# Own x tiles first on one DMA queue, and three groups of warm-up transposes on TensorE

## What was changed

The second pair of x moves from ScalarE's queue to SyncE's, right behind the first pair and in front of the weights. The 20 warm-up transposes become 28, with 4 more between the transposes of the two pairs and 12 more between those of the second pair and `ffn_up`.

```diff
-WARM_UP = 20
+WARM_UP = (28, 4, 12)
...
             def _(sp):
-                sp.dma_start(x[:, 0:HT, :], x_dram[:, 0:HT, :]).then_inc(ld.x[0], 16)
+                for m in range(2):
+                    tiles = slice(HT * m, HT * (m + 1))
+                    sp.dma_start(x[:, tiles, :], x_dram[:, tiles, :]).then_inc(ld.x[m], 16)
                 for i, (c0, c1) in enumerate(GU_PIECES):
                     sp.dma_start(gu_raw[:, :, c0:c1], gu_in[:, :, c0:c1]).then_inc(ld.gu[i], 16)
...
             def _(act):
-                act.dma_start(x[:, HT:CT, :], x_dram[:, HT:CT, :]).then_inc(ld.x[1], 16)
                 act.dma_start(scales[:, :, :], scales_in).then_inc(ld.scale, 16)
...
+                def keep_warm(turns):
+                    for _ in range(turns):
+                        pe.transpose(bank[7][:, 0:P], ident[:, :], ident[:, :])
+
                 pe.wait_ge(pr.ident, 1)
-                for _ in range(WARM_UP):
-                    pe.transpose(bank[7][:, 0:P], ident[:, :], ident[:, :])
+                keep_warm(WARM_UP[0])
                 norm_transpose(pe, 0)
+                keep_warm(WARM_UP[1])
                 norm_transpose(pe, 1)
+                keep_warm(WARM_UP[2])
```

## The program it belongs to

```python
x = L0_attn_hidden_states                       # (4, 1024, 256)
x = x + 0.5 * ffn(layernorm(x))
x = x + attention(layernorm(x))                 # softmax(q k^T / sqrt(192)) v, rope on 64 of 192
x = x + 0.5 * ffn(layernorm(x))
def ffn(x):
    g = (x @ gate_w.T) * gate_s
    u = (x @ up_w.T) * up_s
    return ((silu(g) * u) @ down_w.T) * down_s
```

## Where the time went without the edit

| what | value |
|---|---|
| time, median of 3 runs | 341.56 us (340.79 to 341.61) |
| time of the profiled execution | 341.53 us |
| its span, slowest core (core 1) | 339.7 us (the cores: 337.6 to 339.7) |
| TensorE busy | 322.5 us, 95% |
| VectorE, ScalarE, GpSimd busy | 255.3, 229.0, 227.1 us |
| first pair of x in use on core 1 / core 5 | from 5.89 us / from 4.01 us |
| granted TensorE clock, core 1, 4 to 8 us | 1.00 |
| 8 to 10 us | 0.84 |
| 10 to 16 us | 0.50 |
| 16 to 18 us | 0.95 |
| 32 to 340 us | 0.99 |

### One profiled run, no edit

The page is one execution under the profiler, slowest core; times in us unless marked ns, Lnnn a source line. Parts: engine busy times, 40 slices in busy tenths (PEclk is TensorE's granted clock), DMA queues, the critical chain, the costliest instruction groups (busy, mean ns, idle before and its releaser), DMA issues.

```text
span 339.7 us, 5644 instructions; the slowest of 8 cores (337.6 to 339.7 us)
## 1 busy us (share of the span) xinstructions
PE 322.5 (95%) x1860; PEld 257.9 (76%) x1860; DVE 255.3 (75%) x422; ACT 229.0 (67%) x422; POOL 227.1 (67%) x207
## 2 busy tenths in 40 slices
PE   5899999999699999999999999999998989989996
PEld 4876889897357787787787777877876767768986
DVE  2476978788978797787878878878899957675632
ACT  2447623524478888887887988788878778856342
POOL 2553854673458987887887788878888577533513
PEclk9599999999899999999999999999999999999999
DMA  6999100000000000000000000000000000000000
GB/s 169 323 337 331 41 0 2 16 1 2 1 0 2 0 0 3 0 2 16 0 3 1 1 2 1 2 0 0 2 1 0 3 0 0 3 0 3 0 33 31
DMA packets 4748, 11.37 MB, mean 33 GB/s; under 512 B 624, under 2 KB 3568, under 8 KB 4080
## 3 DMA queue, kind: packets, MB, share of 16 engines
q1 hardware_dynamic: 4160, 10.62, 9.9%
q10 hardware_dynamic: 560, 0.40, 0.4%
HBM read 10.43 MB, written 0.52 MB: 32 GB/s over the span
## 4 chain that ended last, share of the span: by engine, by line
PE 77%; DVE 8%; POOL 6%; issue 5%; ACT 3%; DMA 2%; DVEq 0%; POOLq 0%; ACTq 0%
PE s_pair L1567 21%; PE pre_bank L1517 8%; PE pair L1584 7%; PE pair L1494 6%; PE pair L577 5%; PE pair L1596 4%; PE pre_bank L577 4%; PE bank L1630 3%; PE bank L593 3%; POOL odd_lows L831 2%; PE pre_bank L666 2%; PE s_pair L666 2%; PE bank L1607 2%; DMA x<-in_x 2%; POOL even_lows L831 1%
## 5 line engine op out<-in xcount | busy, mean ns | idle before, releaser
L1064 ACT ACTIVATE prob<-s_pair,raise_p 128x512 f32<-128x512 f32 x128 | 87.6, 686 | 32.8 <-PE s_pair L1567 28.8
L831 POOL TENSOR_TENSOR odd_lows<-prob,p_hi 128x512 f16<-128x512 f32 x53 | 72.9, 1389 | 24.8 <-ACT p_hi L1076 21.0
L831 POOL TENSOR_TENSOR even_lows<-prob,p_hi 128x512 f16<-128x512 f32 x53 | 72.9, 1386 | 21.1 <-ACT p_hi L1076 15.2
L1312 DVE TENSOR_REDUCE mx<-pre_bank 128x1 f32<-128x1024 f32 x58 | 70.8, 1221 | 18.3 <-PE pre_bank L1517 17.8
L1076 ACT ACTIVATE p_hi<-prob 128x512 fp32r<-128x512 f32 x120 | 75.4, 628 | 0.0
L1567 PE MATMUL s_pair<-q_hi,kst_lo 128*128 128x512 f32 x128 | 51.9, 405 | 0.4 <-issue 0.2
L1567 PE MATMUL s_pair<-q_hi,kst_hi 128*128 128x512 f32 x128 | 50.2, 392 | 0.0
L1567 PE MATMUL s_pair<-q_lo,kst_hi 128*128 128x512 f32 x128 | 50.1, 391 | 0.0
L1584 PE MATMUL pair<-p_hi,vst 128*128 128x512 f32 x128 | 40.1, 395 | 1.0 <-DVE p_hi L1346 1.0
L1517 PE MATMUL pre_bank<-kst_hi,q_hi 128*128 128x512 f32 x116 | 38.0, 409 | 3.1 <-DVE mx L1312 3.0
L1517 PEld LDWEIGHTS pre_bank<-kst_hi,q_hi 128*128 128x128 f32 x116 | 20.6, 191 | 14.0 <-issue 6.8
(11 more groups left out here) (239 smaller groups left out, 779.7 us busy)
## 6 DMA issues: line engine op xcount, KB each, us to landing
qn_raw<-in_qn SPq DMA_DIRECT2D x2, 1024.0 KB, 15.4
ow_raw<-in_ow SPq DMA_DIRECT2D x1, 2048.0 KB, 20.1
kvu<-in_kvu SPq DMA_DIRECT2D x1, 1024.0 KB, 11.0
qp_raw<-in_qp SPq DMA_DIRECT2D x1, 1024.0 KB, 21.5
dn_raw<-in_dn SPq DMA_DIRECT2D x1, 768.0 KB, 14.5
gu_raw<-in_gu SPq DMA_DIRECT2D x2, 256.0 KB, 6.3
gu_raw<-in_gu SPq DMA_DIRECT2D x1, 512.0 KB, 7.6
x<-in_x SPq DMA_DIRECT2D x1, 512.0 KB, 22.8
```

The source lines that it names most:

```text
L831: vec.tensor_tensor(p_lo[n % 2][:, kt, :], prob[:, kt % PROB_BUFS, :], f32(p_hi[:, kt % SPLIT_BUFS, :]), ALU.subtract).then_inc(done, 1)
L1064: nc.scalar.activation(prob[:, kt % PROB_BUFS, :], S_BANK[kt % 2], ACT.Exp, bias=raise_p[:, :], scale=SCALE).then_inc(at.e, 1)
L1312: nc.vector.reduce_max(mx[n % 2][:, b:b + 1], maxima_bank(n, b), AX).then_inc(at.mx, 1)
```

## Forecast, written ahead of the run

Bound on the slowest core by the chain from x landing through normalise, transpose and split to 24 matmuls mostly at 1.2 GHz; -2.25 + 0.6 - 0.2 = -1.85 us takes 341.56 to about 339.8 us, range 338.8 to 341.6.

## Timing with the edit

Change in run time: -0.44%.

The change made the kernel faster: 340.12 us (median of 7 runs) against 341.61 us for the kernel before in the same comparison, ratio 0.9956, 95% interval 0.9942 to 0.9969. In a later comparison it was 340.23 against 341.33 us, ratio 0.9967, interval 0.9955 to 0.9980. The forecast of 339.8 us was 0.3 us too low.

What follows compares the result with a forecast made beforehand.

Steps and rivals of the forecast that it cites:

- The term for the matmuls: Before the first matmul stage: 24 matmuls of 256 columns go from 5.15 to about 2.9 us at 2.4 GHz, -2.25 us.
- The strongest way to the other side: TensorE idles before the first transposes, some core's clock falls, 12 fillers cost 2.6 us: about 343.3 us; slower given 0.14.
- The 28 were taken as free: At the start: the 28 warm-ups end before the first transposes at 8.89 us, so they cost nothing.
- The fillers: Before the first matmuls: the 4 cost almost nothing, the 12 take 1.3 us and end 0.6 us late, +0.6 us.
- x was taken to land 0.2 us earlier: Loads at the start: x tiles in front of the queue may land 0 to 0.5 us earlier, taken as -0.2 us.
- What is won here reaches the end: From first 512-column matmul to end: 323.4 us on core 1, 323.7 on core 4, so later slack absorbs the shift.
- the forecast's sum: Core 1, before the first matmul stage: -2.25 + 0.6 - 0.2 = -1.85 us, a little less on other cores.

## Looking back

### Why the prediction was right

The main cause of the measured outcome, 341.61 to 340.12 us, is that the longer warm-up brings TensorE to the 2.4 GHz level on every core and holds it there for the first 24 matmuls. They took 3.93 to 5.15 us before and 2.95 us on every core after. With 28 warm-ups and nothing else of the change, the mean span of the cores fell from 338.46 to 337.12 us, exactly as with the whole change on the same chip. With the queue move alone (the second pair of x right behind the first on SyncE's queue) it fell by 0.1 us, and the time did not move (ratio 0.9993, interval 0.9972 to 1.0015). So without the longer warm-up no gain was seen. How much of the slowest core's 1.5 us the longer warm-up gives by itself stays open: with it alone the ratio was 0.9988 (0.9973 to 1.0002), with it and the fillers but not the queue move 0.9982 (0.9959 to 1.0004), while with it and the queue move it was 0.9956, 0.9960 and 0.9967, all with intervals below 1.

- The term for the matmuls, -2.25 us on the slowest core from 5.15 to 2.9 us, was right: 5.15 became 2.96 us on that core, and 2.94 to 2.96 us on the others.
- The strongest way to the other side was that the clock falls in the idle time between the 28 warm-ups and the real transposes. That did not happen: with 28 warm-ups all eight cores of all six profiles showed 2.95 us, also where TensorE then waited and nothing filled the waits.
- The 28 were taken as free, since they end before the real transposes begin. So it was on the cores where x comes late. Where x came early they held the transposes up by as much as 0.9 us: on one core, with the queue move and no fillers, x was in use from 3.68 us, the warm-ups took 6.2 us, and the transposes began only directly behind them, at 7.56 us. On most cores they began 3.0 us behind x, which would be 6.7 us here.
- The fillers (4 and 12 more dummy transposes between the real ones and the matmuls) were put at +0.6 us. From the first real transposes to the first matmul it took 2.72 us with them against 2.30 us on core 1 before, so +0.4 us; the step was a little too large. What neither the forecast nor its range used is that the fillers bring nothing: 28 warm-ups with the queue move and no fillers gave ratio 0.9960, the change 0.9956.
- x was taken to land 0.2 us earlier. In the profiles x was in use from 4.98 us at the latest after, 5.89 us before, and over three profiles with two queues the mean core used it from 4.65 us, over five with one queue from 4.06 us, so the step was under-sized. Not all of it reached the matmuls, because two things came later: the weights' first piece was in use from 7.4 us instead of 6.9 us (means of the same profiles), so on some cores ScalarE split the weights where it should have split the transposes, and the second pair of x, now behind the first, sometimes came late (6.01 us against 3.94 us for the first, on one core). With 28 warm-ups and no fillers the first matmul began at 9.92 us with one queue and at 9.84 us with two, on the mean core; with the fillers at 10.24 and 9.86 us with one and 10.46 with two; with 20 warm-ups at 9.73 and 10.20 us. So the profiles show a gain of up to 0.6 us or none, and whether it reaches the time stays open, as said above.
- "What is won here reaches the end" held as a slope: 2.62 us of extra delay at this place (24 more fillers) made the mean span 2.7 to 2.8 us longer. It failed as a whole. The slowest arrival at the first 512-column matmul moved by 2.7 us, more than the 1.85 us of the forecast's sum. But core 3, the slowest of the changed kernel, took 324.8 us from there to the end, where no core of the profile before took more than 323.8. It lost 1.43 us in the first attention scores, which it ran in part with a granted clock of 0.50. The mean core lost too: from its first 512-column matmul to the end it took 323.5 us before and 323.8 to 324.9 us in the six profiles with 28 warm-ups, where 15 of 48 cores had such slow scores, against 1 of 16 with 20 warm-ups. It doesn't need an earlier start: with the 2.62 us of extra delay 3 of 8 cores had them too. What brings it about was not tested.

That the number came out within 0.3 us is therefore partly luck: the arrival moved some 0.8 us more than the sum had it, and a loss of over 1 us behind it, which the sum didn't have, took that back.

With 28 warm-ups, which began at 1.5 us on every core, TensorE needed 4.7 to 6.2 us for them, by the core; at 6.2 us nearly all of them ran at the low pace of 0.22 us each. With 20 warm-ups some cores stayed at the low pace until 14 us, and others had reached the high one by their real transposes and lost it again in the waits behind them. The Trainium skill, TensorE: Matmul & The Clock Gate, section "What's actually happening", says that the low clock is the default state and activity releases it, and that the point of transition varies. The traces agree with both.

The first pair of x came 0.6 us earlier and the weights 0.5 us later (means of five profiles with one queue against three with two) when the second pair of x was taken out of the other queue and put in front of the weights. The Trainium skill, DMA: Bandwidth & Descriptors, section "Issuing engines are not separate DMA queues", says that transfers started by different engines run on the same DMA engines and interleave. The earlier first pair fits that; the later weights would also follow from their new place in the queue.

### What to carry to other kernels

When a short stage comes right after a wait, compare its matmul step (start to start) with the same shape later in the kernel; if it is twice as long, try work that keeps TensorE busy ahead of that stage. Eight more dummy transposes were enough here and took 1.3 us off the mean core, where reordering the loads alone took 0.1 us. Reordering loads on shared DMA engines moves the wait to whatever now stands behind: check the tile that was overtaken and the engine that serves both. In a kernel on many cores judge a change at the start by the mean span of all cores as well as by the slowest core, since a later loss of clock on one core can hide a gain that all of them have. The metric is still the slowest core's, and a gain of the mean is not yet a gain of it.

### What the runs showed of the hardware

A granted clock of 1.00 at the start of a trace is no proof of the high level. On core 0 of the kernel before it stands at 1.00 from 12 to 14 us, while the 256-column matmuls follow each other at 0.21 us, not at 0.12:

```profile
12.00:14.00 2.00, 2.00 (x12) 1.00 1.03 331
```

```profile
12.45 0.41 PE L577 MATMUL pair<-xT_hi,gu_lo 128*128 128x256 f32 x1
12.66 0.41 PE L577 MATMUL pair<-xT_lo,gu_hi 128*128 128x256 f32 x1
12.88 0.41 PE L577 MATMUL pair<-xT_hi,gu_hi 128*128 128x256 f32 x1
```

Cores 0, 5 and 7 were like this, and their mean clock of 0.995, the best of the eight, hid that their 24 matmuls took 4.65 to 4.92 us. The step between matmuls, not the clock column, was the measure to trust.

The second loss of clock, in the waits ahead of attention, is in all eight profiles, on every core. By the core and the execution it is over before the scores or lasts into them, at a price of 1.2 to 1.6 us on the cores where it lasts longest. In every profile of a changed kernel the slowest core was one of these. Why an execution falls on one side or the other was not tested.
